# Attention over 32 graphs: four wide SBUF moves a batch instead of sixteen, and another order of the last three batches

### What does this kernel compute?

```python
# x (32, 256, 384), adj (32, 256, 256) bool, weights (384, 384), biases (384,)
q, k, v = heads(x @ Wq + bq), heads(x @ Wk + bk), heads(x @ Wv + bv)   # 6 heads of 64
scores = einsum('bhqd,bhkd->bhqk', q, k) / sqrt(64)
probs = softmax(scores + where(adj, 0, -9e15)[:, None], axis=-1)
ctx = einsum('bhqk,bhkd->bhqd', probs, v)                               # heads joined again
y = x + ctx @ Wf + bf
out = (y - mean(y)) / sqrt(var(y) + 1e-5)                               # over the 384 features
```

### Which lines change?

The blocks lie in SBUF by group of 32 source partitions first. The transposes take keys that are four apart (a step of 16 bytes in the read of `probs`), so that one DMA from 32 partitions fills all 128 partitions of the destination; four DMAs a batch take the place of sixteen, with the same bytes in all. At the end, ScalarE's `ctx_high` of batch 29 is placed around the copies of v of batch 31, VectorE's `ctx_low` of batch 29 around the first mask of batch 31, and the contexts of batch 30 come ahead of all six turned heads.

```diff
-        blocks = pair("blocks", [P, J, QUADS, HEADS, J, BLOCK])
+        blocks = pair("blocks", [P, QUADS, J, HEADS, J, BLOCK])
...
-            return n * (8 * QUADS * QUADS) + 8 * QUADS * QUADS * (2 - par)
+            return n * (8 * QUADS) + 8 * QUADS * (2 - par)
...
                 for i in range(QUADS):
-                    for r in range(QUADS):
-                        sp.dma_start(to[r * BLOCK:(r + 1) * BLOCK, :, i].rearrange("p k h j b -> p k (h j b)"),
-                                     blocks[par][i * BLOCK:(i + 1) * BLOCK, :, r].rearrange("p k h j b -> p k (h j b)")
-                                     ).then_inc(moved[par], 16)
+                    sp.dma_start(to[:, :, i].rearrange("p k h j b -> p k (h j b)"),
+                                 blocks[par][i * BLOCK:(i + 1) * BLOCK].rearrange("p r k h j b -> p (r k) (h j b)")
+                                 ).then_inc(moved[par], 16)
...
 # TensorE, end()
                     late_product(n - 2, j, ctx_hi, ctx_lo)
-                pe.wait_ge(ident_in, 16)
-                for h in range(3):
-                    turn_head(h, 2 + h)
 
                 pe.wait_ge(moved[1 - n % 2], moves(n - 1, 1 - n % 2))
...
-                for h in range(3, HEADS):
-                    turn_head(h, (5, 2, 3)[h - 3])
+                pe.wait_ge(ident_in, 16)
+                for h in range(HEADS):
+                    turn_head(h, TURN_HEAD[h])     # TURN_HEAD = (2, 3, 4, 5, 2, 3)
...
 # ScalarE, slot(), and end() without its first two ctx_high; its head_out calls follow ctx_high(n - 1, ...)
+                    late = isinstance(s, int) and s == B - 2
+                    if late:
+                        ctx_high(s - 1, 0)
                     for j in range(J):
                         copy_v(s + 1, j, 1 - par)
+                    if late:
+                        ctx_high(s - 1, 1)
...
 # VectorE, turn_blocks()
-                t = dve.transpose(blocks[par][:, :, :, h].rearrange("p k r j b -> p j (k r) b"),
-                                  probs[:, h].rearrange("p j (m a) -> p j m a", a=BLOCK))
+                t = dve.transpose(blocks[par][:, :, :, h].rearrange("p r k j b -> p j k r b"),
+                                  probs[:, h].rearrange("p j (k a r) -> p j k r a", k=J, a=BLOCK))
...
 # VectorE, end()
                 dve.wait_ge(mask_done, B)
+                ctx_low(n - 2, 0)
                 mask_scores(B, 0, par)
+                ctx_low(n - 2, 1)
                 mask_scores(B, 1, par)
-                ctx_low(n - 2, 0)
                 mask_scores(B, 2, par)
                 invert(n, 0)
-                ctx_low(n - 2, 1)
```

More of the change, by code:

```diff
@@ L27 @@
 WARMING = 19
+TURN_HEAD = (2, 3, 4, 5, 2, 3)
 QK_HEAD = (4, 5, 2)
@@ L79, in build @@
         inv = sb("inv", [P, HEADS, J])
-        blocks = pair("blocks", [P, J, QUADS, HEADS, J, BLOCK])
+        blocks = pair("blocks", [P, QUADS, J, HEADS, J, BLOCK])
         probsT = sb("probsT", [P, J, QUADS, HEADS, J, BLOCK])
-        moved_late = blocks[1]
+        moved_late = blocks[1][:].rearrange("p r k h j b -> p (r k h j b)").rearrange(
+            "p (k i h j b) -> p k i h j b", k=J, i=QUADS, h=HEADS, j=J)
         turned = probsT[:].rearrange("p k i h j b -> p (k i h j b)").rearrange("p (h k j t) -> p h k j t", h=HEADS, k=J, j=J)
@@ L595, in end @@
                 n = B - 1
-                for part in range(2):
-                    ctx_high(n - 2, part)
                 for h in range(HEADS):
                     exps(n, h)
-                for h in range(3):
-                    head_out(h, 2 + h)
                 for part in range(2):
                     ctx_high(n - 1, part)
-                for h in range(3, HEADS):
-                    head_out(h, (5, 2, 3)[h - 3])
+                for h in range(HEADS):
+                    head_out(h, TURN_HEAD[h])
                 for part in range(2):
```

### What does the profiler show before the change?

The page is one execution under the profiler, slowest core; times in us unless marked ns, Lnnn a source line. Parts: engine busy times, 40 slices in busy tenths (PEclk is TensorE's granted clock), DMA queues, the critical chain, the costliest instruction groups (busy, mean ns, idle before and its releaser), DMA issues.

```text
span 588.9 us, 15282 instructions
## 1 busy us (share of the span) xinstructions
PE 581.1 (99%) x4843; PEld 535.4 (91%) x4843; DVE 463.3 (79%) x1605; ACT 424.5 (72%) x1263; POOL 474.2 (81%) x421
## 2 busy tenths in 40 slices
PE   8999999999999999999999999999999999999996
PEld 8999999999999999999999999999999999999975
DVE  5769777788777797777797777887777987777976
ACT  5887786677786677776677866777866777766782
POOL 0889888888788987888878888887889878888773
PEclk9999999999999999999999999999999999999999
DMA  8256466666565665556665555665666756565672
GB/s 265 69 134 165 109 167 159 160 178 145 148 159 159 159 179 138 154 158 159 165 153 152 158 158 158 177 146 148 160 158 160 182 135 154 153 167 140 165 185 82
DMA packets 69976, 91.56 MB, mean 155 GB/s; under 512 B 10305, under 2 KB 65857, under 8 KB 69953
## 3 DMA queue, kind: packets, MB, share of 16 engines
q1 hardware_dynamic: 69952, 91.27, 58.9%
HBM read 29.89 MB, written 12.58 MB: 72 GB/s over the span
## 4 chain that ended last, share of the span: by engine, by line
PE 97%; DVE 1%; DMA 1%; issue 0%; SPq 0%; POOLq 0%; POOL 0%; ACT 0%; DVEq 0%
PE bank_s L294 53%; PE bank_c L294 16%; PE bank_c L355 14%; PE bank_s L338 13%; DMA wk_raw<-wk_dram 1%; PE bank_s L434 0%; PE bank_c L441 0%; PE bank_s L441 0%; DVE probs L639 0%; DVE ctx_lo L651 0%; POOLq L39 0%; DVE stats L675 0%; DVE wk_lo L623 0%; DVE y L670 0%; POOL rstd L831 0%
## 5 line engine op out<-in xcount | busy, mean ns | idle before, releaser
L824 POOL TENSOR_TENSOR probs<-probs,inv 128x512 f32<-128x512 f32 x192 | 198.2, 1042 | 88.8 <-DVE inv L646 85.8
L639 DVE CUSTOM_DVE_ANT_0 probs<-bank_s,mask 128x256 f32<-128x256 f32 x384 | 141.3, 418 | 97.4 <-PE bank_s L338 97.4
L495 ACT ACTIVATE probs<-probs,least 128x256 f32<-128x256 f32 x384 | 190.7, 515 | 1.4 <-DVE least L639 1.3
L837 POOL TENSOR_TENSOR qk_lo<-qk,qk_hi 128x512 fp32r<-128x512 f32 x93 | 123.2, 1350 | 1.7 <-ACT qk_hi L521 1.7
L659 DVE STREAM_TRANSPOSE blocks<-probs 128x512 f32<-128x512 f32 x186 | 124.5, 692 | 0.0
L512 ACT ACTIVATE qk<-bank_s,bcol 128x256 f32<-128x256 f32 x96 | 45.7, 476 | 104.0 <-PE bank_s L294 104.0
L355 PE MATMUL bank_c<-probsT,v 128*64 128x256 f32 x720 | 84.3, 383 | 0.0
L294 PE MATMUL bank_s<-xT_hi,wk_hi 128*128 128x256 f32 x288 | 80.5, 279 | 0.3 <-DVE wk_lo L623 0.3
L294 PE MATMUL bank_s<-xT_lo,wk_hi 128*128 128x256 f32 x288 | 80.5, 280 | 0.0
L294 PE MATMUL bank_s<-xT_hi,wk_lo 128*128 128x256 f32 x288 | 80.4, 279 | 0.0
L294 PE MATMUL bank_s<-xT_lo,wq_hi 128*128 128x256 f32 x288 | 80.3, 280 | 0.0
(11 more groups left out here) (88 smaller groups left out, 1443.4 us busy)
## 6 DMA issues: line engine op xcount, KB each, us to landing
probsT<-blocks SPq DMA_DIRECT2D x480, 96.0 KB, 2.1
xT_raw<-xT_dram SPq DMA_DIRECT2D x32, 384.0 KB, 3.2
resid<-x_dram SPq DMA_DIRECT2D x32, 384.0 KB, 4.7
out_dram<-y SPq DMA_DIRECT2D x31, 384.0 KB, 5.1
adj_in<-adj_dram SPq DMA_DIRECT2D x32, 64.0 KB, 2.8
blocks<-blocks SPq DMA_DIRECT2D x16, 96.0 KB, 2.1
wq_raw<-wq_dram SPq DMA_DIRECT2D x3, 192.0 KB, 4.6
wk_raw<-wk_dram SPq DMA_DIRECT2D x3, 192.0 KB, 4.7
```

The lines of the kernel that those rows point to most:

```text
L495: e = act.activation(probs[:, h, j, :], probs[:, h, j, :], ACT.Exp, bias=least[:, h, j:j + 1], scale=-1.0, accum_out=total[:, h, j:j + 1])
L639: m = dve.tensor_tensor_reduce(probs[:, h, j, :], score_bank(h, par)[:, j * T:(j + 1) * T], mask[par][:, j, :], -SCALE, LEAST_START, ALU.a ...
L824: pool.tensor_tensor(probs[:, h], probs[:, h], inv[:, h, :].unsqueeze(2).to_broadcast((P, J, T)), ALU.mult).then_inc(probs_done[h], 1)
L837: pool.tensor_tensor(qk_lo[:, c], qk[:, c], qk_hi[:, c].bitcast(F32), ALU.subtract).then_inc(qk_done[c], 1)
```

### What were the times without the change?

| | |
|---|---|
| median of the runs | 590.78 us |
| the profiled execution's own time | 591.12 us |
| its span in the trace | 588.9 us |
| TensorE (PE) busy | 581.1 us (99%) |
| VectorE (DVE) busy | 463.3 us (79%) |
| GpSimd (POOL) busy | 474.2 us (81%) |
| ScalarE (ACT) busy | 424.5 us (72%) |
| PE's share of the chain that ended last | 97% |
| granted TensorE clock, mean over the span | 0.998 of full speed |
| the 480 moves into probsT | 96.0 KB each, 2.1 us from issue to landing |

### What did the forecast say?

The prediction took TensorE to bound the kernel, busy 581.1 of 588.9 us, with steady batches unchanged. Removing one wait of 1.1 us at the end gave 590.78 - 1.1 = 589.7 us, range 589.2 to 597.5.

### What happened to the run time?

The kernel now needs 2.9% more time.

The changed kernel takes 607.69 us (median of 6 runs, 607.21 to 609.15) beside 590.87 us for the kernel before on the same chip: a ratio of 1.0288, 95% interval 1.0274 to 1.0301. It is slower by 16.8 us.

A forecast was written before the change was run, and what follows sets the result against it.

The forecast's parts named there:

- In the steady batches nothing on another engine holds TensorE: Steady batches: TensorE sets the 17.88 us batch, its work is unchanged, so the four wide moves shorten nothing there by themselves.
- The rival: VectorE's transposes: 16-byte step reads at half rate, six times 0.53 us more, about 598 us; slower by over 0.2%: chance 0.33.
- GpSimd's chain from the sixth division to qk_lo: Within the rival: delayed last division and inverse root end qk_lo near 545.9, 0.3 us late; 8 us over some 28 batches.
- The gap of 1.1 us in front of the output product of batch 29: Kernel's end: TensorE's wait for VectorE's low part of the contexts, 564.38 to 565.49, goes whole, saving 1.1 us.
- Four moves are out and landed by about 564: Kernel's end: four moves land by about 564, contexts of batch 30 start near 567.8, so the new order adds no wait.
- ScalarE's copies of the six heads: Kernel's end: ScalarE's copies, 0.5 us each, should end about 1 us ahead of the last contexts.

### Why was the prediction wrong?

The main cause: a read step of 16 bytes raised VectorE's transpose from 0.69 to 1.10 us, and this filled VectorE. With the step alone put into the old kernel, moves and end as before, the kernel took 608.13 us, ratio 1.0288; with the step alone taken out of the changed kernel it took 590.94 us, ratio 1.0003. (In both, the keys no longer arrive in the order of v, so these two stand for time alone.) The whole change had measured 607.69 us, 1.0288.

- *"In the steady batches nothing on another engine holds TensorE"*, so the sum went by the end alone, 590.78 - 1.1 = 589.7 us. True of the kernel before, and carried over to the changed one with transposes at their old time. That is the step that failed: the sum put the slower read at nothing, with no row of such a read behind it. VectorE's work in a batch rose from 14.34 to 18.09 us, above TensorE's 17.88, and a batch from 17.88 to 18.40. The first scores of the last batch thus began 14.6 us later (576.54 instead of 561.97).
- *The rival: the read runs at half rate, six times 0.53 us fill the 3.19 us for which VectorE is idle in a batch, qk_lo comes 0.3 us late, 598 us.* The right place and the wrong price. A transpose cost 0.40 us more, not 0.53, so the six took 2.4 us, which would have fitted into the idle 3.19. What overfilled VectorE on top of them was not in the sum: the mask went from 0.38 to 1.02 us and the first of two normalisations from 0.48 to about 1.38 (the second had 1.44 before), because the longer transposes pushed them under GpSimd's subtractions. That is shown for the mask: made earlier, where GpSimd stands idle, it took 0.43 us and the kernel 602.17 us. With the inverse of the sixth head early as well, a batch was 17.87 us again with the transposes still at 1.10 and the normalisations at 1.32, and the kernel took 595.6 us; so transposes and normalisations together still fit. That the normalisation is slow by GpSimd's subtractions rests on the timeline; it wasn't moved by itself. The range ended at 597.5 us, below the rival's own 598, and 607.69 lies above both.
- *GpSimd's chain from the sixth division to qk_lo would be 0.3 us late.* This limit exists, and near its price: with only the mask moved, TensorE waited for qk_lo 13 times and a batch took 18.12 us, 0.24 more than before, and with the sixth inverse early too the excess was gone. In the changed kernel no wait for qk_lo is among TensorE's longest.
- *The gap of 1.1 us in front of the output product of batch 29 goes.* It did, wherever the loop kept its rhythm (with neighbouring keys, and with the new end alone). In the changed kernel a wait of 1.78 us for the late first mask took its place.
- *Four moves are out and landed by about 564, so the new order adds no wait.* Wrong by a wide margin. That is 5.9 us behind the first issue at 558.10. Four wide moves took 10.7 us from the first issue to the last landing, sixteen narrow ones 11.8: SyncE issues fewer, but each is longer (5.9 us for four against 10.2 for sixteen), and the last lands 6.4 us after its issue began instead of 2.2. The last move lands 1.1 us sooner after the first issue, not 6. Why a wide move takes so long to issue and to land was not tested. The contexts placed ahead of the heads waited 0.5 us with wide moves and 1.9 with narrow ones, and the new end alone made the kernel slower, 591.79 us, ratio 1.0016. In the changed kernel this wait is 1.19 us. Together the end lost 1.78 + 1.19 - 1.1 = 1.9 us, which with the 14.6 of the batches is the 16.5 by which the span grew.
- *ScalarE's copies of the six heads end ahead of the contexts.* This held: in none of the traces is a wait for them among TensorE's longest.

The Trainium skill bears on two of these. "SBUF — State Buffer", at the end of the section on the DMA port swizzle, describes lines of 16 bytes in SBUF, with full bandwidth for consecutive accesses to one line (two hits a line or more) and a penalty for each access to a new one. The traces agree: two keys apart, two reads fall into a line and the transpose takes 693 ns; four apart, each read has its own line and it takes 1095. The same note calls a step of four fp32 free, and there the measurement decides: it isn't, for this transpose. The section "Who interferes with whom" of that page says that VectorE and GpSimd share a pair of ports as an exclusive lock, the later one blocked until the first one's instruction ends; it holds for VectorE instructions that take the pair, and it counts tensor_scalar, which mask and normalisation are, among those that can. Their times agree: a mask begun at 501.06 within a subtraction took 1.02 us instead of 0.38, and a normalisation 1.44 instead of 0.48. No run here looked at the lock itself.

### What carries over to other kernels?

Before a layout change makes an engine slower, add up its work in a batch against the limiting engine's, and then look at what the delay pushes it into: here the direct 2.4 us would have fitted into 3.19 us of idle time, and with 1.5 us of collisions on top they did not. Moving one of these collisions away, and the one result that GpSimd waited for, gave the loop its old rhythm back with the slow transposes in place. Fewer and larger DMAs with the same bytes need not land sooner; take the time from the first issue to the last landing from a trace before you place their reader earlier. Where an engine is shown as busy 100% before and after, compare the length of its stretches and not its share.

### What did the runs show of the hardware?

- VectorE's 32 by 32 transpose of 128 x 512 float32 takes 692 ns with neighbouring elements, 693 with a read step of 8 bytes and 1095 with 16: at these three steps a cliff, not a slope. The step of 8 bytes was run once; 12 bytes were not run.
- In the changed kernel with mask and inverse early, after a wait of 3.4 us TensorE came back at a granted clock of 0.50, the lower of its two levels (1.2 GHz), and 24 matmuls took 5.39 us instead of 2.81; after waits of 1.2 us (changed kernel) and 1.9 us (new end alone) the clock stayed at 1.00. The cost of a wait for a late DMA was nearly doubled in this way.
- Three DMAs of 384 KB between partitions, one behind the other, took SyncE's queue 0.62, 0.61 and then 2.88 us to issue, and the fourth landed 6.4 us after its issue began; those of 96 KB took 0.59 to 0.60 us each.
- A VectorE tensor_scalar that ran beside GpSimd's float32 subtractions took 1.02 us instead of 0.38 (128 x 512) and 1.44 instead of 0.48 (128 x 384).
